# Spreading the softmax maxima over eight heads by a short copy and a DMA, in place of one broadcast copy on ScalarE

## What was changed

ScalarE copies the 24x256 maxima's parts once from PSUM into a new SBUF tile. It waits for its own copy, and issues a DMA from its own queue, which reads the tile with the eight heads as a repeated (stride 0) dimension and writes the 24x2048 block of Q's stack. TensorE's turned products of heads 0 and 8 wait for the DMA instead of the copy; all other waits on the copy stay on the copy.

```diff
+        self.m_in = [s(f"m_in{hf}") for hf in range(2)]
...
+        mrows = sb("mrows", [P, 2, S], BF16)
...
             def turned(a, r, h):
                 if h % 8 == 0:
-                    pe.wait_ge(a.m_cut, r.n * 2 + h // 8 + 1)
+                    pe.wait_ge(a.m_in[h // 8], r.n * 16 + 16)
...
             def maxima_cut(a, r, hf, b):
+
                 act.wait_ge(a.mt_made, r.n * 2 + hf + 1)
-                go(Qst[r.par][QROWS:SROWS, 8 * hf:8 * hf + 8, :],
-                   ps[QROWS:SROWS, b, 0:S].unsqueeze(1).to_broadcast([MROWS, 8, S]), ACT.Copy).then_inc(a.m_cut, 1)
+                if r.past(1):
+                    act.wait_ge(a.m_in[hf], r.n * 16)
+                go(mrows[QROWS:SROWS, hf, :], ps[QROWS:SROWS, b, 0:S], ACT.Copy).then_inc(a.m_cut, 1)
+                act.wait_ge(a.m_cut, r.n * 2 + hf + 1)
+                act.dma_start(Qst[r.par][QROWS:SROWS, 8 * hf:8 * hf + 8, :],
+                              mrows[QROWS:SROWS, hf, :].unsqueeze(1).to_broadcast([MROWS, 8, S])).then_inc(a.m_in[hf], 16)
```

## What the kernel has to compute

```python
x = x + _L0(x, cond)      # attention, 16 heads, with a gate and a field term
x = x + _L1(x, cond)      # quaternion rotation, linear
x = x + _L2(x, cond)      # top-2 mixture of 8 experts
x = x + _L3(x, cond)      # attention, then SwiGLU

def _attention(x, Wq, Wk, Wv, Wo):            # of _L3; that of _L0 is alike
    q = (x @ Wq.T).reshape(B, L, H, dh)       # H = 16, dh = 16, L = 256
    k = (x @ Wk.T).reshape(B, L, H, dh)
    v = (x @ Wv.T).reshape(B, L, H, dh)
    attn = jnp.einsum('blhd,bmhd->bhlm', q, k) / scale
    p = jax.nn.softmax(attn, axis=-1)
    o = jnp.einsum('bhlm,bmhd->blhd', p, v).reshape(B, L, D)
    return o @ Wo.T
```

## Baseline

| | |
|---|---|
| median of 3 runs | 1831.83 us (1826.62 to 1832.28) |
| the profiled execution's own time | 1827.03 us |
| its span | 1825.5 us |
| TensorE matmul busy | 1634.1 us (90%) |
| VectorE busy | 830.5 us (45%) |
| ScalarE busy | 802.2 us (44%) |
| GpSimd busy | 506.7 us (28%) |
| the copy that is changed (line 1272) | 64 times, 119.7 us busy, 1870 ns each |
| DMA | 131319 packets, 169.59 MB |
| granted TensorE clock, 60 to 600 us (in phase A) / 1060 to 1760 us (in phase C) | 0.95 / 0.96 of full speed |
| TensorE busy in those stretches | 461.68 of 540 us / 626.41 of 700 us |
| share of the DMA engines in those stretches | 0.47 / 0.31 |

### Profiler output for the unedited kernel

One profiled execution on the slowest core, in us unless ns is written; L12 is line 12 of the kernel. 1 busy time (PEld: TensorE's weight loads), 2 busy tenths in 40 slices (PEclk: granted clock), 3 DMA queues, 4 the chain that ended last, 5 costly groups with the idle time before them and its releaser, 6 DMA issues.

```text
span 1825.5 us, 30995 instructions
## 1 busy us (share of the span) xinstructions
PE 1634.1 (90%) x9842; PEld 1262.4 (69%) x9843; DVE 830.5 (45%) x1934; ACT 802.2 (44%) x1585; POOL 506.7 (28%) x829
## 2 busy tenths in 40 slices
PE   6789989999749999999999936699989999999998
PEld 4456656666438888888888823477767777777766
DVE  5568778788730000000000026466646655556543
ACT  3456656676512222222222214455545555555431
POOL 1144545555430000000000035433333344342000
PEclk7899999999969999999999978899999999999999
DMA  6555545555432122121222134333323223332100
GB/s 161 164 145 144 132 119 143 128 145 143 171 119 84 34 89 88 35 83 34 89 83 86 34 96 118 89 88 84 79 80 79 79 80 87 85 87 70 36 10 13
DMA packets 131319, 169.59 MB, mean 93 GB/s; under 512 B 15248, under 2 KB 107440, under 8 KB 130432
## 3 DMA queue, kind: packets, MB, share of 16 engines
q1 hardware_dynamic: 108912, 118.07, 24.6%
q0 software_dynamic: 12496, 40.64, 6.6%
q10 hardware_dynamic: 9792, 9.44, 1.5%
HBM read 108.31 MB, written 55.59 MB: 90 GB/s over the span
## 4 chain that ended last, share of the span: by engine, by line
PE 73%; issue 7%; DVE 6%; ACT 4%; DMA 3%; POOL 1%; SPq 1%; ACTq 0%; DVEq 0%; POOLq 0%
PE ps L1077 14%; PE ps L1102 11%; PE ps L1086 7%; PE ps L1068 7%; PE ps L1184 6%; PE ps L768 6%; PE ps L890 5%; PE ps L866 4%; PE ps L876 4%; PE ps L905 2%; PE ps L925 2%; PE ps L1166 2%; ACT pr L1267 1%; ACT Qst L1272 1%; DMA Qst<-qk_parts 1%
## 5 line engine op out<-in xcount | busy, mean ns | idle before, releaser
L1565 DVE TENSOR_REDUCE mx<-ps 128x2 f32<-128x512 f32 x512 | 349.5, 690 | 177.5 <-PE ps L866 154.2
L1267 ACT ACTIVATE pr<-ps 128x512 f32<-128x512 f32 x512 | 299.7, 598 | 138.8 <-PE ps L876 122.3
L1102 PE MATMUL ps<-xnT,ew 128*128 128x256 f32 x1024 | 248.1, 387 | 24.7 <-issue 14.7
L1077 PE MATMUL ps<-hid,ew 128*128 128x256 f32 x1152 | 255.3, 380 | 1.3 <-ACT hid L1347 1.0
L1752 DVE TENSOR_TENSOR ey<-ps,eb 128x512 f32<-128x512 f32 x36 | 24.9, 692 | 499.2 <-PE ps L1086 499.2
L866 PE MATMUL ps<-Kst,Qst 96*128 96x256 bf16 x1024 | 202.2, 281 | 49.6 <-DMA Qst<-qk_parts 27.7
L1077 PEld LDWEIGHTS ps<-hid,ew 128*128 128x128 f32 x1152 | 216.0, 190 | 30.9 <-ACT hid L1347 3.0
L1102 PEld LDWEIGHTS ps<-xnT,ew 128*128 128x128 f32 x1024 | 186.1, 191 | 63.4 <-issue 25.5
L876 PE MATMUL ps<-Qst,Kst 120*128 120x256 bf16 x1024 | 198.0, 275 | 16.8 <-ACT pr L1267 15.2
L866 PEld LDWEIGHTS ps<-Kst,Qst 96*128 96x128 bf16 x1024 | 87.9, 100 | 137.7 <-DVE mx L1565 43.8
L1347 ACT ACTIVATE hid<-ps,c 128x256 f32<-128x256 f32 x144 | 59.7, 472 | 207.8 <-PE ps L1068 207.8
(11 more groups left out here) (235 smaller groups left out, 2198.1 us busy)
## 6 DMA issues: line engine op xcount, KB each, us to landing
qk_parts<-parts SPq DMA_DIRECT2D x64, 384.0 KB, 2.7
Kst<-qk_parts SPq DMA_DIRECT2D x64, 192.0 KB
Qst<-qk_parts SPq DMA_DIRECT2D x64, 192.0 KB
ex<-expert_in SPq DMA_DIRECT2D x37, 256.0 KB, 2.7
expert_out<-ey ACTq DMA_DIRECT2D x36, 256.0 KB, 2.1
Kst<-qk_parts SPq DMA_DIRECT2D x64, 128.0 KB
Qst<-qk_parts SPq DMA_DIRECT2D x64, 128.0 KB
ew<-in_W POOLq DMA_DIRECT2D x16, 512.0 KB, 5.7
```

Source lines behind the costliest of these rows:

```text
L1077: last = mm(bank(2 + m, 0), w2[:, k, m * P:m * P + P], hid[:, 0, k, :], start=k == 0, stop=k == MB - 1)
L1102: last = mm(bank(b, u), Wgu[:, k, lo:lo + P], n2T[:, k, :], start=k == 0, stop=k == KB - 1)
L1267: go(pr[:, h % 8, :, :].rearrange("p a s -> p (a s)"), bank(T_BANK + h % 2), ACT.Exp, scale=SCALE).then_inc(a.exp_done, 1)
L1565: v.reduce_max(mx[:, :, h], two(S_BANK + h % 2), axis=AX).then_inc(a.s_max, 1)
```

## Timing with the edit

About level: a run takes 0.40% more time than it did.

The kernel with the change takes 1839.03 us (median of 12 runs, 1833.7 to 1843.92), the kernel before 1830.24 us beside it (12 runs, 1825.24 to 1835.94). The ratio is 1.0040, 95% interval 1.0026 to 1.0054: about 7 us slower by the ratio (the medians lie 8.8 us apart). ScalarE's busy time fell from 802.2 to 708.6 us, and none of that reached the end. Part of the 93.6 us is not free time, since the page does not count the issuing of a DMA as busy: 64 issues of 0.79 us make 51 us.

What follows compares the result with a forecast made beforehand. TensorE was taken to alternate with what it waits for, the second-half copies being on that chain in both attention phases. From about 1831 us, 19 us saved gave 1813 us, range 1798 to 1831 us.

Steps and rivals of the forecast that it cites:

- 0.9 us saved for each second half, two thirds of 29 us, about 19 us: Both attention phases: 1.0 us against 1.9 us per second-half copy, over 32 copies 29 us, two thirds counted for waits further on.
- ScalarE holds for 1.0 us: ScalarE at each second half: about 0.5 us for the short copy, 0.1 us for the wait, 0.4 us for the issue.
- It lands 2.1 us after its issue, and the first half has about as much room: Before head 8's product: issued near 410.0, landed by about 412.5, needed at 414.60; the first half has similar room.
- The added traffic should cost the other transfers little: Whole kernel: 64 spreads of 96 KB add 6.3 MB beside 169.6 MB, at little cost to other transfers.
- The strongest way to the other side: First phase: spreads land 2 to 3 us late, TensorE waits 1.5 us for 32 halves, about 1860 us; slower: chance 0.10.

## Review

### Why the prediction was wrong

The kernel became 0.4% slower, from 1830.2 to 1839.0 us; 1813 us were forecast. Each row's maxima go to Q's stack in two halves, for heads 0 to 7 and for heads 8 to 15. The main cause is twofold, and both parts are measured. ScalarE's shorter copy was worth almost nothing: with the short copy and no DMA behind it the kernel was only 3.9 us faster (ratio 0.9979, interval 0.9966 to 0.9993). And the DMA that spreads the rows costs about 11 us: with it the ratio is 1.0040. The loss comes with phase A, the first attention: with the change in phase A alone the kernel took 1.0044 times the time before.

**"0.9 us saved for each second half, two thirds of 29 us, about 19 us": the step that failed first.** The chain of waits before passes through ScalarE's copy once per row in either phase, and the forecast took all of the time saved on ScalarE in the second half as time saved in the row, less a third. The chain names at each moment only what came last. In phase C eight of TensorE's own products, from 1492.70 us on, ran beside the copy, and the activation that everything waited for needs their result: it started 2.39 us after the copy's start before and 2.28 us after, with ScalarE idle in front of it for 0.31 us. So 0.11 us came of the 1.5 us by which the copy became shorter. In phase A the second path was that of oT, the normalised output of the heads, from VectorE's product through SyncE's issues to the landing of four transfers: in the row looked at, the time from the copy's start to the product that reads oT was 5.45 us before, and 5.18 us both with the spread and with the short copy alone, and in the latter TensorE's waits for oT rose from 4.2 to 11.7 us. A discount of one third was far too small; the second path had to be read.

**"ScalarE holds for 1.0 us": it held for 1.33 us.** The copy takes 0.38 us, not 0.5, and the issue 0.79 us, not 0.4; from the copy to the next Exp it is 1.33 us in phase A, where 1.9 us was there before. So ScalarE was free 0.57 us earlier and not 0.9. The issue time was taken from a DMA in the experts' stage of another shape. It does not follow the bytes: 12 KB take 0.74 us and 96 KB 0.79 us.

**"It lands 2.1 us after its issue, and the first half has about as much room": right for the second halves, wrong for the first.** The room is as forecast: in the kernel before it is 5.2 us from the start of the copy to the product that needs it for second halves, and 4.9 to 5.2 us for first halves. In rows 3 to 14 of phase A the last packet of a second half's spread ended 2.17 to 2.22 us after its issue began, and no product waited for it. The first halves' packets took 3.6 to 5.2 us, and the four of them that stood on the chain of waits landed 4.96 to 5.73 us after their issue. They are issued a few microseconds behind a load of x and a store of x of 256 KB each (issued at 365.29 and 365.76 us, the spread at 369.16 us), the second halves are not issued behind these; that this is what slows them is argued from the order and not shown by a run. In all TensorE waited 9.7 us in 8 waits for a spread to land, 6.0 us of it in 5 waits for first halves and 3.8 us in 3 for second halves. Only 2.4 us of it fell between 100 and 460 us; 4.6 us fell in the first row and 2.8 us after 460 us, at the end of the phase. The forecast took one landing time, from a stage where the DMA engines are busy for 0.20 of the time (phase A: 0.51), for both halves. DMAs of phase A itself landed after 3.2 us (384 KB, parts of Q and K to their store) to 7.9 us (the loads of x).

**"The added traffic should cost the other transfers little": not settled.** With the full spread written to a scratch tile that nobody reads, the ratio is 1.0018, with one eighth of its pieces 1.0000, and with no DMA 0.9979. So a small DMA on ScalarE costs about 4 us, its issue included, the seven eighths of the pieces added to it about 3 us, and the rest, with TensorE's waits for the landing, about 4 us. Each of these steps is nearly as uncertain as it is large; only their sum of 11 us is firm. The Trainium skill, page "DMA: Bandwidth & Descriptors", section "Issuing engines are not separate DMA queues", says that DMAs of all issuing engines run on the same DMA engines and that another issuer saves only the time to initiate. The step from 1.0000 to 1.0018, for traffic that leaves by ScalarE's own queue, fits it, within its uncertainty.

**The strongest way to the other side in the forecast** was named rightly, a spread that lands late in phase A, but priced at 48 us for 32 waits of 1.5 us. It was 9.7 us in 8 waits, part of which was made up later in the kernel. With the gain at 3.9 us instead of 19, costs of 11 us in all were enough.

**What the forecast did not name: the granted clock.** With the change TensorE was granted less of its clock. The median over 12 executions is 0.9545 of full speed, against 0.959 to 0.9595 over three sets of 20 to 29 executions of the kernel before; it was 0.958 with the copy alone and 0.955 with the full spread that nobody waits for. Among executions of the kernel before, too, the longer ones tend to have less of it: 1828.06 us at 0.964, 1838.34 us at 0.956. In the traces TensorE is at the lower of its two levels (1.2 and 2.4 GHz) for 143 us before and 160 us after. One place where the two differ lies in the last rows of phase A, from 460 to 470 and from 470 to 480 us, first before, then after (us, busy time of PE, PEld, DVE, ACT and POOL, granted clock, DMA share, GB/s):

```profile
460.00:470.00 10.00, 7.27 (x56) 4.69 (x57) 7.28 (x19) 4.74 (x6) 1.07 (x5) 1.00 0.45 165
470.00:480.00 10.00, 9.72 (x80) 6.52 (x79) 8.24 (x24) 6.47 (x12) 5.38 (x8) 1.00 0.22 72
...
460.00:470.00 10.00, 6.47 (x55) 3.88 (x52) 7.60 (x19) 3.74 (x7) 2.63 (x11) 1.00 0.67 247
470.00:480.00 10.00, 8.78 (x53) 5.76 (x53) 5.83 (x12) 3.41 (x9) 2.17 (x4) 0.83 0.08 27
```

TensorE was busy for 6.47 of 10 us there before its clock fell to the lower level (at 472.4 us), where in the kernel before it had been busy for 7.27 of 10 us and kept the upper one. With the copy alone the clock fell there too (at 469.1 us), so this one place is not the DMA's doing. A wait may so be paid twice, as idle time and as slower products behind it; how much of the 11 us is the clock, no run separates.

**Left open.** Spreading only the first halves, in both phases, gave a ratio of 1.0003, spreading only phase A's second halves 1.0006, and both halves in phase A 1.0044. The costs do not seem to add, and no run shows why. With the full spread written to the scratch tile and both copies kept in the first two rows of each phase, issuing phase A's second-half DMA at head 8 instead of head 3 changed nothing (1.0059 against 1.0058), which speaks against the place just ahead of oT's transfers. Of the 10.4 us by which the traced execution of the change was late at the first turned product of phase C, 4 us arose between the experts and that product. The change in phase A alone, which leaves phase C as it was, shows 3.7 us there, so they are not from phase C's spreads; their cause is open.

### What to carry to other kernels

An instruction on the chain of waits can be shortened only down to the next path that ends beside it: find, in the timeline, the other operand of the first instruction behind it, and take the difference, not the length. Replacing 1.5 us of an engine by a DMA pays only where the time to landing fits the room before the reader, at each place where it is issued: here the same DMA took 2.2 us at one place of the row and up to 5.2 us at another. A further DMA can cost even if nobody waits for it: here 56 of them, with their issues, took about 7 us. And a wait that a trace shows is not yet a cost: the longest one here was made up within a row.

### What the hardware showed beyond that

ScalarE's queue takes 0.79 us to issue a DMA of 192 pieces from 24 partitions, 0.74 us for 24 pieces, and 0.39 us for the 256 KB of 128 partitions in the experts' stage: more bytes took less time. A copy of 24x2048 elements takes 1.87 us and one of 24x256 takes 0.38 us. With the first halves alone spread by DMA, the very first spread of the kernel, while the first rows were being set up, stood on the chain for 12.25 us, from 50.22 us on.
